# Two attention layers, one query group apart and unrolled over the images, with another share of the splits

## What was changed

The two layers of a pair no longer stand at the same group: in slot s of an image, layer 1 of image b does group s while layer 0 of image b + 1 does group s - 1. The stage `fill` is gone for the pairs. Its work is placed in three others: `first_slot` (layer 1's group 0, with most of the next image's projections and first row tiles beside it), `last_slot` (layer 0's group 7, with six of the eight key groups of layer 1's first row tiles beside it), and `between`, which ends layer 0 and begins layer 1 of the same image. All loops over images, groups and key groups are unrolled in every engine's program. Of the eight splits of a pair of key groups POOL makes six instead of five; in `first_slot` and `last_slot` it makes three of four. Two of the four scaled copies of x1, ScalarE's before, are made by VectorE from the first.

```diff
-    POOL_CHUNKS, EASY = [(0, 2, 3), (0, 2), (0, 2)], 2
+    POOL_CHUNKS = {"solo": ((0, 2), (0, 2)), "pair": ((0, 2, 3), (0, 2, 3)), "edge": ((0, 2, 3), (0, 2, 3))}
...
@@ tensor
-            round_of([(0, 0)])
-            with pe.Fori(0, B - 1) as b:
-                round_of([(1, b), (0, b + 1)])
-            round_of([(1, B - 1)])
+            fill_alone(0)
+            for g in range(NG - 1):
+                solo_slot(0, 0, g)
+            last_slot(None, 0)
+            for b in range(B - 1):
+                between(b, b + 1, False)
+                first_slot(b, b + 1)
+                for s in range(1, NG):
+                    pair_slot(b, b + 1, s)
+                last_slot(b, b + 1)
+            between(B - 1, None, True)
+            for g in range(NG):
+                solo_slot(1, B - 1, g)
+            turn_rows(1, B - 1, NG - 1, group_no(B, 0) + 1)
...
+            def step(layer, b, g, kt, c, two_rows):
+                t = kt * PER + c
+                if g + 1 < NG:
+                    row_tile(b, layer, g + 1, kt + 1, c, two_rows)
+
+                pe.wait_ge(exp_ready[layer], tile0(b, layer, g) + t + (1 if two_cols(b, layer, g) else 2))
+                col_tile(b, layer, g, t + 2)
+                if t == 0:
+                    clear_sums(b, layer, g)
+                weigh(b, layer, g, kt, c, False)
...
+            def pair_slot(b, e, s):
+                for kt in range(NK - 1):
+                    for c in range(PER):
+                        step(1, b, s, kt, c, False)
+                        step(0, e, s - 1, kt, c, False)
...
+            def last_slot(b, e):
+                def beside(kt, c):
+                    if 2 <= kt:
+                        if c == 0:
+                            keys1_wait(e, kt - 2)
+                        row_tile(e, 1, 0, kt - 2, c, True)
+                        if c == 3:
+                            project_values(1, e, kt - 2)
+
+                g = NG - 1
+                for kt in range(NK - 1):
+                    for c in range(PER):
+                        beside(kt, c)
+                        step(0, e, g, kt, c, False)
...
+            def first_slot(b, e):
+                for kt in range(NK - 1):
+                    for c in range(PER):
+                        step(1, b, 0, kt, c, False)
+                        if c == 0 and kt < 4:
+                            project_image(e, kt + 4)
+                        if c == 1 and kt < 5:
+                            project_values(0, e, kt + 3)
+                        if kt < 6:
+                            if c == 0:
+                                keys0_wait(e, kt + 2)
+                            row_tile(e, 0, 0, kt + 2, c)
...
@@ gpsimd
+            def last_slot(b, e):
+                g = NG - 1
+                for kt in range(NK):
...
+                    for c in POOL_CHUNKS["edge"][0]:
+                        split(e, 0, g, kt, c)
+                    pool.wait_ge(split_ready[0][3], group_no(e, g) * NK + kt + 1)
+                    if kt < NK - 1:
+                        x1_lo(e, kt)
+                        pool.wait_ge(x1_lo_ready, group_no(e, kt) + 2)
+                    if kt == NK - 2:
+                        peak_over_partitions(e + 1)
+                        pool.wait_ge(peak_all_ready, e + 2)
+                split_bank(e, g)
...
+            def first_slot(b, e):
+                for kt in range(NK):
+                    if kt < 5:
+                        if kt > 0:
+                            pool.wait_ge(split_ready[1][3], group_no(b, 0) * NK + kt)
+                        stack0_lo(e, kt + 3)
+                        pool.wait_ge(stack0_ready, group_no(e, kt + 3) + 2)
+                    for c in POOL_CHUNKS["edge"][1]:
+                        split(b, 1, 0, kt, c)
```

More of the change, by code:

```diff
@@ L84, in tile0 @@
         return group_no(b, g) * T[layer]
[L86 to L112, removed]
+    PAIR_END = [(1, 0), (0, 0), (1, 1), (0, 1), (0, 2), (1, 2), (0, 3), (1, 3), (0, 4), (0, 5)]
+    SOLO_END = [[(0, k) for k in range(6)], [(1, k) for k in range(4)]]
     with ExitStack() as ctx:
@@ L289, in upper, with row_bank_of, col_bank_of, two_cols @@
             return view[:, slot, 2 * first + 1:2 * (first + count):2]
[L291 to L300, removed]
+        def row_bank_of(layer, i, two):
+            return row_ps[:, (layer + i) % 2 if two else layer, :]
+        def col_bank_of(layer, c, two):
+            return col_ps[:, (layer + c) % 2 if two else layer, :]
+        def two_cols(b, layer, g):
+            return b == B - 1 if layer == 1 else b == 0 and g < NG - 1
         block = ctx.enter_context(nc.Block())
@@ L341, in _ @@
             with sp.Fori(B - 2, B) as b:
-                with sp.Fori(0, NG) as g:
+                for g in range(NG):
                     store_group(b, g)
@@ L348, in _, with row_tile @@
         def _(pe):
[L349 to L354, removed]
+            def row_tile(b, layer, g, kt, i, two=False):
+                if layer == 1 and kt == 0 and i == 0:
+                    pe.wait_ge(q1b_cleared, group_no(b, g) + 1)
+                    pe.sem_inc(y_seen, 1)
+                pe.wait_ge(row_free[layer], tile0(b, layer, g) + kt * PER + i + (1 if two else 2))
+                ps = row_bank_of(layer, i, two)
                 queries = bass.ds(g * GROUP + i * P, P)
@@ L400, in weigh @@
             def weigh(b, layer, g, kt, c, last):
[L402 to L410, removed]
+                pe.wait_ge(split_ready[layer][c], group_no(b, g) * NK + kt + 1)
+                values = (v0, v1)[layer][:, kt * PER + c, :]
                 w = (MAIN[0], 2 * C + 1)[layer]
@@ L462, in clear_sums @@
                           start=True, stop=False, skip_group_check=True)
[L464 to L478, removed]
@@ new lines, in end_step @@
+            def end_step(layer, b, g, k, two_rows, turn):
+                s = NC - PER + k
+                rows_from = T[layer] - PER
+                if s < rows_from and g + 1 < NG:
+                    row_bank(b, g + 1, k, two_rows)
+                if s >= rows_from and g + 2 < NG:
+                    row_tile(b, layer, g + 2, 0, s - rows_from, two_rows)
+                ahead = s + 2
+                at = g if ahead < T[layer] else g + 1
+                if at < NG:
+                    pe.wait_ge(exp_ready[layer], tile0(b, layer, g) + s + (1 if two_cols(b, layer, at) else 2))
@@ L520, in turn_rows @@
+                        col_tile(b, layer, at, ahead - T[layer])
+                if s < NC:
+                    weigh(b, layer, g, NK - 1, s - NC + PER, s == NC - 1)
+                else:
+                    weigh_bank(b, g, s - NC)
+                if s == rows_from and g + 1 < NG:
+                    turn()
+            def turn_rows(layer, b, g, other_free):
+                pe.wait_ge(yt_free[1 - layer], other_free)
+                pe.wait_ge(y_ready[layer], group_no(b, g) + 2)
                 pe.sem_inc(y_seen, 1)
@@ new lines, in between @@
+            def between(b, e, two_rows):
+                first_rows(1, b, NK - 2, two_rows)
+                if e is not None:
+                    project_image(e, 0)
+                project_values(1, b, NK - 2)
+                turn_rows(0, b, NG - 1, group_no(b, 0) + 1)
+                if e is not None:
+                    project_image(e, 1)
+                project_out(b, NG - 1)
+                if e is not None:
+                    project_values(0, e, 0)
+                    first_rows(0, e, 0)
+                first_rows(1, b, NK - 1, two_rows)
+                project_values(1, b, NK - 1)
+                if e is not None:
+                    project_image(e, 2)
+                for k in range(PER):
+                    first_end(1, b, k, two_rows, lambda: turn_maxima_1(b, 0, group_no(b + 1, 0)))
+                    if e is not None and k == 0:
+                        project_values(0, e, 1)
+                        first_rows(0, e, 1)
+                if e is not None:
+                    project_image(e, 3)
+                    project_values(0, e, 2)
@@ new lines, in fill_alone, with solo_slot @@
+            def fill_alone(e):
+                image_hi(e, 0)
+                for j in range(NK):
+                    if j + 1 < NK:
+                        image_hi(e, j + 1)
+                    for i in range(2):
+                        stack_hi(e, j, i)
+                for k in range(PER + BC):
+                    first_end(0, e, k)
+            def solo_slot(layer, b, g):
+                for t in range(2, NC - PER + 2):
+                    exp_tile(b, layer, g, t)
+                for _, k in SOLO_END[layer]:
+                    end_step(layer, b, g, k)
+                take_sums(b, layer, g)
@@ new lines, in pair_slot @@
+            def pair_slot(b, e, s):
+                for t in range(2, NC - PER + 2):
+                    exp_tile(b, 1, s, t)
+                    exp_tile(e, 0, s - 1, t)
```

(249 more changed lines are left out.)

808 lines of the change are left out of this document (362 added, 446 removed).

## The program it belongs to

```python
# layer 0
g_x, theta_x, phi_x = conv1x1(x, g_w, g_b), conv1x1(x, theta_w, theta_b), conv1x1(x, phi_w, phi_b)
y  = softmax(theta_x^T phi_x) g_x              # 4096 x 4096 per image, 32 channels
y1 = softmax(phi_x^T mb * 32**-0.5) mb         # bank: 256 entries
x  = conv1x1(y, W_w, W_b) + x + conv1x1(y1, Wz1_w, Wz1_b)
# layer 1
adj = softmax(x^T x)                           # 4096 x 4096 per image, 64 channels
x = (adj (x^T weight))^T + x
```

## The kernel as it stood

| what | value |
|---|---|
| time, median of 3 runs (lowest to highest) | 5748.77 us (5748.12 to 5752.35) |
| span of the profiled execution | 5750.4 us |
| TensorE busy | 5158.9 us, 90% |
| VectorE busy | 4722.0 us, 82% |
| ScalarE busy | 3459.2 us, 60% |
| POOL busy | 3241.2 us, 56% |

### One profiled run, no edit

How to read it: one execution, slowest core, us unless ns; L and a number is a source line. 1 busy time by engine, 2 the same in 40 slices (tenths; PEclk the granted TensorE clock), 3 DMA queues, 4 the chain that set the end, 5 groups by cost and what they waited for, 6 DMA issues and landing times. The chain is left out here.

```text
span 5750.4 us, 169870 instructions
## 1 busy us (share of the span) xinstructions
PE 5158.9 (90%) x54528; PEld 3044.0 (53%) x54528; DVE 4722.0 (82%) x8029; ACT 3459.2 (60%) x5185; POOL 3241.2 (56%) x2782
## 2 busy tenths in 40 slices
PE   5877999889997899979999799997999969998899
PEld 2433555545555455544555455563555636555466
DVE  7877888788886888868888688886888868887676
ACT  4555666656666566665666656665666756666455
POOL 3444666556665566655666556664666646666333
PEclk8886999979998799988999789996999969999799
DMA  0000000000000000000000000000000000000000
GB/s 20 6 10 1 4 5 5 9 1 6 4 5 9 1 6 5 5 7 1 6 5 6 7 4 4 5 7 6 4 5 5 8 2 2 2 2 3 3 3 4
DMA packets 16819, 29.11 MB, mean 5 GB/s; under 512 B 3600, under 2 KB 4304, under 8 KB 16592
## 3 DMA queue, kind: packets, MB, share of 16 engines
q1 hardware_dynamic: 16592, 25.85, 1.7%
HBM read 17.45 MB, written 8.39 MB: 4 GB/s over the span
## 5 line engine op out<-in xcount | busy, mean ns | idle before, releaser
L802 POOL TENSOR_TENSOR w_rest<-w_exp 128x512 f16<-128x512 f32 x2440 | 2826.7, 1171 | 2021.5 <-ACT w_exp L666 1940.4
L986 DVE TENSOR_REDUCE max_part<-row_ps 128x1 f32<-128x512 f32 (+1 forms) x3840 | 2581.2, 684 | 592.5 <-PE row_ps L362 330.5
L666 ACT ACTIVATE w_exp<-col_ps,scales 128x512 f32<-128x512 f32 x2048 | 1408.0, 687 | 1146.9 <-PE col_ps L386 1139.8
L416 PE MATMUL acc_ps<-v,w_exp 128*128 128x65 f16 (+2 forms) x14336 | 1722.8, 207 | 198.0 <-POOL w_rest L802 118.9
L666 ACT ACTIVATE w_exp<-col_ps,scales_now 128x512 f32<-128x512 f32 x2048 | 1406.0, 687 | 655.4 <-PE col_ps L382 652.8
L416 PE MATMUL acc_ps<-v,w_rest 128*128 128x65 f16 (+2 forms) x14336 | 1709.4, 207 | 0.0
L416 PEld LDWEIGHTS acc_ps<-v,w_exp 128*128 128x128 bf16 x14336 | 1231.2, 99 | 842.1 <-DVE w_rest L1020 197.9
L1020 DVE TENSOR_TENSOR w_rest<-w_exp 128x512 f16<-128x512 f32 x1656 | 1384.8, 841 | 175.0 <-ACT w_exp L666 174.5
L416 PEld LDWEIGHTS acc_ps<-v,w_rest 128*128 128x128 f16 x14336 | 1198.1, 99 | 382.6 <-issue 11.8
L361 PE MATMUL row_ps<-k1a,q1a 128*128 128x512 f16 (+1 forms) x1920 | 760.6, 396 | 86.0 <-DVE max_part L986 72.5
L358 PE MATMUL row_ps<-k,q 96*128 96x512 f16 (+1 forms) x1920 | 770.8, 402 | 53.4 <-DVE neg_max L991 22.7
(11 more groups left out here) (167 smaller groups left out, 5362.2 us busy)
## 6 DMA issues: line engine op xcount, KB each, us to landing
x_sb<-x_dram SPq DMA_DIRECT2D x128, 128.0 KB, 2.6
out_dram<-out_sb SPq DMA_DIRECT2D x64, 128.0 KB, 2.3
w_stat<-wstat_dram SPq DMA_DIRECT2D x1, 192.0 KB, 2.4
w_proj<-weights_dram SPq DMA_DIRECT2D x1, 144.0 KB, 2.7
bank<-bank_dram SPq DMA_DIRECT2D x1, 128.0 KB, 2.1
g_bias<-g_bias_dram SPq DMA_DIRECT2D x1, 64.0 KB, 2.1
ident<-ident_dram SPq DMA_DIRECT2D x1, 64.0 KB, 2.2
w_out<-out_w_dram SPq DMA_DIRECT2D x1, 32.0 KB, 2.2
```

Of the source, the lines that this page charges most:

```text
L416: mm = pe.matmul(at, part, values, start=False, stop=last, skip_group_check=True)
L666: act.activation(w_exp[layer][:, c % PER, :], col_bank_of(b, layer, c), ACT.Exp, scale=by).then_inc(exp_ready[layer], 1)
L802: pool.tensor_tensor(w_rest[layer][:, c, :], w_exp[layer][:, c, :], upper(exp_upper[layer], c, 0, GROUP), ALU.subtract).then_inc(split_p[l ...
L986: v.tensor_reduce(max_part[layer][:, i, bass.ds(kt, 1)], row_bank_of(b, layer, i, spare), AX_X, ALU.max)\
```

## Measured

Slower: a run takes 4.9% more time than it did.

The changed kernel takes 6033.73 us, the kernel before beside it 5750.56 us: 1.0487 times as long (95% interval 1.0473 to 1.0502), slower by 283 us where 220 us less were forecast.

The account below looks back on a forecast made before the run. TensorE was taken to pace the full pair groups (77.57 of 80 us busy). Rounds of 671 us save 168 us over seven, the ends 35 more: about 5545 us, 5530 without loop branches, between 5390 and 5660.

Parts of the forecast that it names:

- a round of two layers: One round of the changed kernel: 6 x 75 + 62 + 62 + 57 + 40 = 671 us, 24 us less than before.
- The full pair slots: Six slots a round: VectorE loses 6.7 us of splits, POOL gains 9.4 with room left; 75 us each instead of 77.
- The passage between the layers: Between layer 0's end and layer 1's start: a chain of dependencies with TensorE mostly idle, an estimated 40 us.
- the fill: Stage of the kernel before: 88 us of a 694.8 us round at a granted clock of 0.64, removed by the change.
- The last slot: POOL's slot: 25 splits of 1171 ns, 14 subtractions of x1 and the reduction over partitions, about 57 us.
- The first slot: VectorE's slot: 64 reductions of 684 ns, 8 splits of 841 ns and some 11 us of projection work, 62 us.
- the seventh: The seventh pair slot of a round, which lacks layer 1's row tiles: 62 us.
- The last image's layer 1 loses its fill: Last image's layer 1 alone: a fill of about 85 us gives way to a passage of 40.
- The loops' branches: All engines' programs, unrolled: with the loops' branches gone, the time goes from about 5545 to 5530 us.
- The way to the other side: Edge slots' in-order queues wait on each other: round 749 us, time about 6050; chance 0.12 for slower by over 0.2%.
- the 35 us that the forecast takes off at both ends: Last image's layer 1 swaps its fill for a passage, first image's last slot gets some 10 us longer: 35 us saved.

## Review

### Why the prediction was wrong

The main cause of the slowdown is POOL's sixth split (six instead of five of the eight splits of a pair of key groups): with this share alone put back to five of eight, the changed kernel took 5828 us instead of 6034, 206 us of the 283 us that it had lost. Some 166 of them arose at the end of the pair slots: with the sixth split taken from POOL in the last key group of each slot only, it took 5868 us. The same share in the kernel before, nothing else changed, cost that one 142 us (5897 us).

It is not the whole of the miss. The forecast gave a round of two layers 671 us and it took 744; with the share put back it still took 715, and 5828 us lie above the forecast's range. Nearly all of what is left is two stages that were taken too short, the passage between the layers (40 us forecast, 60 measured) and the last slot (57 forecast, 77 measured with that share).

- **The full pair slots: POOL gets the sixth split because it has room, and they take 75 instead of 77 us.** This step failed. The room was read from sums, 51 of 80 us busy, and in the middle of a full slot POOL did find it: the steps ran at 2.02 us with either share. At the slot's end it did not matter how much POOL did but when. Its splits closed up with the split of the memory bank's exponentials behind them, VectorE's four small instructions for the next group's maxima ended only with POOL's, 2.7 us instead of 1.5, and TensorE, waiting for these maxima, idled 1.8 us instead of 0.3. The 1.5 us of idling then cost more than themselves: behind 34 of 35 such stalls TensorE's granted clock was lower, 0.53 to 0.83 of its full speed over the next 10 us. Full slots took 79.9 us; the one behind which the clock stayed at 1.00 took 76.8. With the sixth split on VectorE in the last key group alone they took 75.7, which is near the forecast of 75; the old kernel's 76.2 were TensorE's pace already, so the split had little to win and an end to lose.

  The Trainium skill, "SBUF — State Buffer", section "Who interferes with whom", states that VectorE and GpSimd share one pair of ports under an exclusive lock, and that VectorE contends for it in its two-port modes or with two inputs in SBUF. The trace agrees in its times (three of the four small instructions, 0.47, 1.09 and 1.08 us long, ended 0.02 to 0.04 us behind a POOL instruction's end, and the fourth, behind the last of POOL's, took 0.21) and in that the reductions out of PSUM kept their 0.69 us; that the lock is the mechanism no run here isolates.

- **The passage between the layers: a chain of dependencies, an estimated 40 us.** It was mis-sized: some 60 us, at a granted clock of 0.53. Part of it was no chain but one bank: the change gave each layer a single PSUM bank for its row tiles there, where the fill of the kernel before had two for each, and TensorE and VectorE handed it to and fro at 1.40 us a tile. With both banks in turn, and five of eight, the kernel took 5755 us, 73 us less than with five of eight alone. This is the second cause, and with the first it makes 279 of the 283 us.

- **The last slot: set by POOL's queue, about 57 us.** It took 81 us, and 77 with five of eight. POOL's busy time was summed up, 47 us measured, but the sum is not what paced the slot: TensorE idled for 30 of the 81 us. About 15 of these are its wait for the split behind POOL's reduction over partitions, as in the kernel before (13.3 us there). For the rest two attempts to free POOL's queue didn't help: with one split of four moved to VectorE in the first and the last slot, the last slot fell to 76 but the stretch with the first slot grew by 12.5 us, and with the subtractions for the low parts of x1 moved to VectorE the last slot grew to 89.5 us. A low clock (0.69) and waits handed round from queue to queue are seen; which of them sets the slot is left open.

- **The first slot: VectorE's, 62 us; the seventh lacks layer 1's row tiles, 62 us.** The first slot took some 64 us. The seventh took 70 us, and 61.8 with five of eight.

- **The last image's layer 1 loses its fill, 45 us.** Right: it took 54 us less.

- **The loops' branches, 15 us off the time.** No row stood behind this term; the steps of the full slots ran at 2.02 us with loops and without, and no run isolates the rest.

- **The way to the other side** was named at 6050 us and the time was 6034, but by another road, and the nearness is luck. It had the edge slots waiting on each other, first slot, last slot and passage at 85, 80 and 60 us and the full slots unchanged at 77. The last slot and the passage came out so, the first slot did not, and the full slots, held safe, were where most of the loss against the kernel before arose. Nor does its sum give 6050: 749 us a round are 54 us more, 379 for seven, and with the 35 us that the forecast takes off at both ends that makes about 6090 us.

Put together: where a fill and a first group took 169.7 us (the fill 93.5 of them, not 88), a passage, the first slot and the first pair slot take 196.2, and the last slot is 11 us longer. What the pair slots give for it, a seventh of 61.8 us instead of 75.0, is there with five of eight only. Without its two faults the new order is worth nothing measurable, 1.001 times the kernel before (1.0 to 1.0019): seven rounds are still 46 us longer and the first image 10, and the last image's layer 1 gives 54 back.

### What to carry to other kernels

Before moving work to an engine with room, look at what stands beside its new work at the stage's end, where the critical engine waits for a chain of small instructions: here a free gap of half a microsecond was worth more than the 6.7 us of VectorE that the move saved. A stall of TensorE cost here its own length and, at most slot ends, the slower clock behind it, so count the matmuls of the next stretch and not its busy time. And when a stage is dissolved into others, check that what it relied on, here two banks for tiles that two engines hand over, goes along.

### What the runs showed of the hardware

Four VectorE instructions on 128x4 elements took 1.5 us, or 2.7 us where POOL ran five instructions on 128x512 without a gap. An idle time of 1.79 us on TensorE was followed by matmuls of 0.63 instead of 0.38 us (the lower of its two levels, 1.2 GHz against 2.4) and a mean granted clock of 0.66 over 10 us; before 34 of 35 full slots the clock fell behind such a stall, before one it did not. Behind 0.3 to 0.4 us, in the kernel before, it fell before none of 35. Between them the length alone did not decide: behind 0.70 us it fell before 4 of 35 full slots in the changed kernel with five of eight, and behind 0.6 to 0.7 us before 14 of 16 full groups in the kernel before with six of eight, where a stall of 0.5 us stood 2 us ahead of it. The Trainium skill, "TensorE: Matmul & The Clock Gate", section "What's actually happening", states that a gate sets TensorE's clock by how busy the array has been; the trace agrees, with the figures just given. The unrolled programs read more instructions, 8.4 MB instead of 3.3 MB over the two instruction queues, and the steps of a slot ran at the same 2.02 us.
